# A vision tower with mixture of experts: experts on gathered tokens, a pipelined sorting, and one filling per token in the chain

**Trace summary.** How to read it: one execution, slowest core, us unless ns; L and a number is a source line. 1 busy time by engine, 2 the same in 40 slices (tenths; PEclk the granted TensorE clock), 3 DMA queues, 4 the chain that set the end, 5 groups by cost and what they waited for, 6 DMA issues and landing times. The chain is left out here.

```text
span 11770.0 us, 254544 instructions
## 1 busy us (share of the span) xinstructions
PE 10738.0 (91%) x87568; PEld 6624.3 (56%) x87568; DVE 6264.1 (53%) x17573; ACT 3885.1 (33%) x7109; POOL 3213.6 (27%) x5969
## 2 busy tenths in 40 slices
PE   7999999968888888859989989989969999999999
PEld 5666666645555555536656656656644444444444
DVE  7888888856666666633333333333324444444444
ACT  4555555535555555511111111111102222222222
POOL 4655555535555555510100100100100000000000
PEclk9999999979999999969999999999989999999999
DMA  0000000000000000000000000000000000000000
GB/s 7 12 12 12 12 12 12 12 14 14 15 15 15 15 15 15 15 11 2 2 3 2 2 3 2 2 3 2 2 3 11 9 9 9 9 9 8 8 9 9
DMA packets 324801, 103.56 MB, mean 9 GB/s; under 512 B 301143, under 2 KB 324379, under 8 KB 324379
## 3 DMA queue, kind: packets, MB, share of 16 engines
q1 hardware_dynamic: 323708, 96.32, 3.5%
q10 hardware_dynamic: 672, 0.80, 0.0%
HBM read 57.60 MB, written 65.14 MB: 10 GB/s over the span
## 5 line engine op out<-in xcount | busy, mean ns | idle before, releaser
L642 POOL TENSOR_SCALAR k_rows<-kt,head_mask 64x196 f32<-64x196 f32 x3840 | 1691.8, 457 | 1289.3 <-ACT kt L520 1237.0
L1700 PE MATMUL e_bank<-e_xt,e_w 128*128 128x512 f32 x3136 | 1604.5, 641 | 0.0
L567 DVE TENSOR_REDUCE row_max<-bank 128x8 f32<-128x392 f32 x1024 | 576.1, 563 | 972.3 <-PE bank L446 960.7
L530 ACT COPY probs_t<-bank 128x512 f32<-128x512 f32 x1024 | 600.3, 586 | 1409.0 <-PE bank L457 1384.6
L446 PE MATMUL bank<-k_rows,q_rows 128*64 128x392 f32 x3840 | 1004.1, 547 | 4.7 <-POOL k_rows L642 4.5
L1700 PEld LDWEIGHTS e_bank<-e_xt,e_w 128*128 128x128 f32 x3136 | 558.9, 196 | 788.4 <-issue 786.2
L1748 DVE TENSOR_SCALAR e_hid<-e_bank 128x512 f32<-128x512 f32 x784 | 538.2, 689 | 780.2 <-PE e_bank L1700 761.9
L470 PE MATMUL bank<-v_blk,probs_t 128*64 128x18 f32 x16384 | 925.5, 214 | 1.7 <-DVE oa L593 1.7
L470 PEld LDWEIGHTS bank<-v_blk,probs_t 128*64 128x64 f32 x16384 | 823.5, 138 | 169.2 <-issue 160.2
L1746 ACT ACTIVATE e_hid<-e_bank 128x512 f32<-128x512 f32 x784 | 468.2, 597 | 1275.0 <-PE e_bank L1700 1275.0
L1719 PE MATMUL e_bank<-e_hid,e_w 128*64 128x512 f32 x3136 | 869.1, 633 | 0.0
(11 more groups left out here) (363 smaller groups left out, 18467.3 us busy)
## 6 DMA issues: line engine op xcount, KB each, us to landing
first<-xo SPq DMA_DIRECT2D x256, 49.0 KB
xa<-shifted_in SPq DMA_DIRECT2D x256, 49.0 KB
second<-xo SPq DMA_DIRECT2D x256, 49.0 KB
e_xg<-x_tokens SPq DMA_DIRECT2D x98, 128.0 KB, 2.2
out<-e_res SPq DMA_DIRECT2D x98, 128.0 KB, 2.0
x_tokens<-second SPq DMA_DIRECT2D x112, 85.8 KB
shifted_in<-first SPq DMA_DIRECT2D x112, 36.8 KB
shifted_in<-first SPq DMA_DIRECT2D x16, 224.0 KB
```

The lines of the kernel that those rows point to most:

```text
L530: nc.scalar.copy(probs_t[:, p % 2, :, :].rearrange("p a b -> p (a b)"), ps_pt[p % 2][:, :]).then_inc(pt_ready, 1)
L567: nc.vector.tensor_reduce(row_max[:, p % 2, :], s, AX.X, ALU.max).then_inc(max_ready, 1)
L642: i = nc.gpsimd.tensor_scalar(rows_of(group)[0:C, u, windows, h, :], src_k, head_mask[:, h:h + 1], 1.0, ALU.mult, ALU.mult)
L1700: nc.tensor.matmul(ps_h[n % 4][:, :], w1[:, e, half * P:(half + 1) * P], xt[:, u, :], start=True, stop=True).then_inc(h_psum, 1)
```

**Old kernel.**

| | us |
|---|---|
| time, median of 3 runs (11771.74 to 11774.95) | 11771.95 |
| the profiled execution's own time | 11771.69 |
| span of the profiled execution | 11770.0 |
| TensorE busy in the span | 10738.0 (91%) |
| VectorE busy | 6264.1 (53%) |
| ScalarE busy | 3885.1 (33%) |
| GpSimd busy | 3213.6 (27%) |
| TensorE busy from 8600 us to the end (3170 us) | 3040.75, granted clock 0.94 |
| TensorE busy from 5700 to 8300 us | 2363.71 of 2600, granted clock 0.97 |

**Computes.**

```python
h = _L0_tok_ref(x, ...)            # two Swin blocks; 16 images x 3136 tokens x 64 channels
h = h + _L0_attn_ref(_layernorm(h), ...)   # fast weights: a scan over the tokens of each image
h = h + _L0_ffn_ref(_layernorm(h), ...)    # experts

def _L0_attn_ref(x, ...):
    ...
    def step(carry, xs):           # one token of all images; the parameters change with each token
        cp, cm = carry
        k_t, v_t, q_t, a_t, th_t, e_t = xs
        g = jax.vmap(jax.grad(loss_fn))(cp, k_t, v_t)
        ...
    _, ys = jax.lax.scan(step, (cur_p, cur_m), xs)

def _L0_ffn_ref(h, gate_w, gate_b, w1, b1, w2, b2):     # E = 8 experts, 64 -> 256 -> 64, T = 50176
    C = max(1, math.ceil(1.25 * T / E))                 # 7840 seats per expert
    x = h.reshape(T, D)
    probs = jax.nn.softmax(x @ gate_w + gate_b, axis=-1)
    idx = jnp.argmax(probs, axis=-1)
    prb = jnp.take_along_axis(probs, idx[:, None], axis=1)[:, 0]
    one_hot = jax.nn.one_hot(idx, E)
    pos = (jnp.cumsum(one_hot, axis=0) * one_hot).sum(-1).astype(jnp.int32) - 1
    kept = pos < C
    buf = jnp.zeros((E, C, D)).at[idx, jnp.where(kept, pos, C)].set(x, mode='drop')
    hmid = jax.nn.relu(jnp.einsum('ecd,edf->ecf', buf, w1) + b1[:, None, :])
    ybuf = jnp.einsum('ecf,efd->ecd', hmid, w2) + b2[:, None, :]
    y_tok = ybuf[idx, jnp.minimum(pos, C - 1)] * (prb * kept)[:, None]
    return jnp.nan_to_num(y_tok.reshape(B, L, D), nan=0.0, posinf=10000.0, neginf=-10000.0)
```

**Change tried.** In the fast weights, three of the four unread products in a token step are taken out; the one of 384 columns stays.

The experts part is replaced by three parts. `route` goes through 49 turns of 1024 tokens: it normalises, picks the expert, sorts the 128 rows of each tile by expert with a product by a permutation (`moved`), and stores the sorted rows; a table holds, for each expert and tile, at which seat the tile starts and where its rows lie. `experts` goes through 8 x 8192 seats in 128 groups of 512, all of one expert: VectorE finds the row of each seat in the table, GpSimd gathers the rows, and the two layers run with that expert's weights alone; the answers are stored seat by seat. `combine` gathers each token's answer, in 49 turns of 1024, weighs it, and adds it to the residual. Engines run ahead of each other over turns in all three.

```diff
 def step(g, n):                                   # fast weights, TensorE
-                    if n:
-                        keep_busy(ps_dp, 128)
                     for half, bank in enumerate(h_banks):
                         ...
-                    keep_busy(ps_dp, 128)
                     for at, (half, (r, j, b)) in enumerate((h, image) for h in range(2) for image in images()):
                         ...
                     keep_busy(ps_da, 384)
                     need(pe, dp_ready, q + 1)
                     ...
-                    keep_busy(ps_da, 128)
                     need(pe, dp_pad_ready, q + 1)
...
-def experts(nc, V, x, out):
-    ...
+RT = 8
+ROUTES = TOKENS // (RT * P)
+PER = 4
+REGION = 8192
+SLOTS = E * REGION
+def route(nc, V, x, sorted_rows, table):
+    ...
+        def pe_count(pe, turn):
+            need(pe, pick.sem, turn.g * pick.per + 7)
+            rows = [t[:, :, :].rearrange("p t e -> p (t e)") for t in (choice, choice, less)]
+            for part, (what, row) in enumerate(zip((upto, ones, ones), rows)):
+                i = nc.tensor.matmul(ps_count[:, part * RT * E:(part + 1) * RT * E], what[:, :], row, start=True, stop=True)
+            i.then_inc(count_psum, 1)
+        def pe_sort(pe, turn):
+            ...
+            for t in range(RT):
+                if t % 2 == 0:
+                    need(pe, moved_ready, g * RT + (t + 2))
+                i = nc.tensor.matmul(ps_sorted[u][:, t * C:(t + 1) * C], moved[:, u, t, :], xn[:, turn.r, t, :], start=True, stop=True)
+            i.then_inc(sorted_psum, 1)
+        def dve_pick(dve, turn):                   # 7 operations
+            ...
+        def dve_sit(dve, turn):                    # 20 operations, most with a wait for the one before
+            ...
+            for i in range(3):
+                back = 1 << i
+                c.did(tt(sums[i + 1][:, 4:, :], sums[i][:, 4:, :], sums[i][:, 4 - back:4 + RT - back, :], ALU.add))
+                ...
+        def pool_norm(pool, turn):
+            ...
+            nc.gpsimd.tensor_tensor(rstd[:, :], var[:, :], neghalf[:, :], ALU.pow).then_inc(rstd_ready, 1)
+            ...
+            nc.gpsimd.tensor_tensor(xn[:, turn.r, :, :], xc[:, u, :, :], on_tiles(rstd[:, :], C), ALU.mult).then_inc(xn_ready, 1)
+        def pool_move(pool, turn):
+            ...
+            for t in range(RT):
+                nc.gpsimd.tensor_scalar(moved[:, u, t, :], column[:, :], order[:, u, t:t + 1], None, ALU.is_equal).then_inc(moved_ready, 1)
+            def step(dve, turn):
+                if left(turn, 2):
+                    dve_center(dve, turn.on(2))
+                dve_pick(dve, turn)
+                if left(turn, 2):
+                    dve_var(dve, turn.on(2))
+                dve_share(dve, turn)
+                dve_sit(dve, turn)
+def experts(nc, sorted_rows, answers, table, weights):
+    ...
+        def dve_find(dve, e, turn):
+            ...
+            for t in range(PER):
+                c.did(stt(out=skipped[:, t, :], in0=base[:, e, :], scalar=seat[:, r, t:t + 1], in1=jump[:, e, 1:],
+                          op0=ALU.is_le, op1=ALU.mult, accum_out=sums[:, t:t + 1]))
+            ...
+            after(dve, rows_in[r], turn.quad * 16 * PER)
+            nc.vector.tensor_copy(index[:, r, :], row[:, :]).then_inc(index_ready, 1)
+        def pool_gather(pool, turn):
+            r, g = turn.r, turn.g
+            pool.wait_ge(index_ready, g + 1)
+            after(pool, xt_psum, g - 3)
+            settle(pool)
+            for t in range(PER):
+                nc.gpsimd.indirect_dma_start(rows[:, r, t, :], None, sorted_rows, bass.IndirectOffsetOnAxis(ap=index[:, r, t:t + 1], axis=0),
+                                             bounds_check=TOKENS - 1, oob_is_err=False).then_inc(rows_in[r], 16)
+        def pe_hidden(pe, e, turn):
+            ...
+            for half in range(2):
+                nc.tensor.matmul(ps_h[2 * u + half][:, :], w1[:, e, half * P:half * P + P], xt[:, u, :], start=True, stop=True).then_inc(h_psum, 1)
+        def pe_out(pe, e, turn):
+            ...
+            for t in range(PER):
+                for half in range(2):
+                    i = nc.tensor.matmul(ps_y[u][:, t * C:t * C + C], hid[:, u, half, t * P:(t + 1) * P], w2[:, e, half, :],
+                                         start=(half == 0), stop=(half == 1))
+            i.then_inc(y_psum, 1)
+def combine(nc, x, answers, out, table):
+    ...
+        def pool_gather(pool, turn):
+            ...
+            for t in range(RT):
+                nc.gpsimd.indirect_dma_start(got[:, r, t, :], None, answers, bass.IndirectOffsetOnAxis(ap=index[:, r, t:t + 1], axis=0),
+                                             bounds_check=SLOTS - 1, oob_is_err=False).then_inc(got_in[r], 16)
+        def dve_end(dve, turn):                    # seven operations on 128x512, as before on 128x256
+            ...
```

More of the change, by code:

```diff
@@ L1528, in _, with __init__, on, at @@
                 chunks(pool, chunk)
-def experts(nc, V, x, out):
+class Turn:
+    def __init__(self, quad, r):
+        self.quad, self.r = quad, r
+        self.g, self.half, self.odd = quad * 4 + r, quad * 2 + r // 2, r % 2
+    def on(self, by):
+        return Turn(self.quad + (self.r + by) // 4, (self.r + by) % 4)
+def at(g):
+    return Turn(g // 4, g % 4)
+def known(turn):
+    return isinstance(turn.g, int)
+def need(eng, sem, value):
+    if not isinstance(value, int) or value > 0:
+        eng.wait_ge(sem, value)
+        settle(eng)
@@ L1564, in experts @@
[L1564 to L1571, removed]
@@ new lines, in experts @@
+        seat_rows = sb("seat_rows", [P, PER])
+        skipped = sb("skipped", [P, PER, TILES - 1])
+        sums, row = sb("sums", [P, PER]), sb("row", [P, PER])
+        index = sb("index", [P, 4, PER], I32)
+        rows = sb("rows", [P, 4, PER, C])
+        xt = sb("xt", [C + 1, 2, PER * P])
+        hid = sb("hid", [P, 2, 2, PER * P])
+        res = sb("res", [P, 2, PER, C])
+        prep = sem("prep")
+        rows_in, stored = [sem(f"rows_in{i}") for i in range(4)], [sem("stored0"), sem("stored1")]
@@ L1590, in experts @@
+        xt_psum, xt_ready, h_psum, hid_ready, y_psum, res_ready = [sem(n) for n in (
+            "xt_psum", "xt_ready", "h_psum", "hid_ready", "y_psum", "res_ready")]
+        find = Steps(sem("find"), 4 + PER)
+        index_ready = sem("index_ready")
+        base, jump, _, _ = table
+        answers_of = answers.rearrange("(n p k) c -> n p (k c)", p=P, k=PER)
+        per_expert = REGION // (P * PER)
+        groups = E * per_expert
         with nc.Block() as block:
@@ L1592, in _ @@
             def _(sp):
[L1593 to L1602, removed]
+                sp.wait_ge(loaded, 16 * 4)
             @block.gpsimd
@@ L1664, in pe_xt, with steps @@
-        def pe_xt(pe, group):
-            pe.wait_ge(ln.sem, group.g * ln.per + ln.per)
+                nc.vector.memset(xt[C:C + 1, :, :], 1.0)
+        def steps(eng, step):
+            for e in range(E):
+                quad0 = e * per_expert // 4
+                last = quad0 + per_expert // 4 - 1
+                for r in range(4):
+                    step(eng, e, Turn(quad0, r))
+                with eng.Fori(quad0 + 1, last) as quad:
+                    for r in range(4):
+                        step(eng, e, Turn(quad, r))
+                for r in range(4):
+                    step(eng, e, Turn(last, r))
@@ new lines, in on, with sync_store @@
+        def on(e, turn, by):
+            other = turn.on(by)
+            if not known(other):
+                return e, other
+            return (other.g // per_expert, other) if 0 <= other.g < groups else None
+        def sync_store(sp, turn):
+            u, g = turn.odd, turn.g
+            need(sp, res_ready, g + 1)
+            sp.dma_start(answers_of[bass.ds(g, 1)].rearrange("n p k -> p (n k)"), res[:, u, :, :].rearrange("p k c -> p (k c)")).then_inc(stored[u], 16)
+        def dve_find(dve, e, turn):
+            r, g, c = turn.r, turn.g, find
+            c.start(g)
+            if known(turn) and g % per_expert < 4:
+                after(dve, find.sem, (g - 3) * find.per)
+                c.did(ts(seat[:, r, :], seat_rows[:, :], float(g % per_expert * P * PER), None, ALU.add))
+            else:
+                dve.wait_ge(find.sem, (g - 3) * find.per)
+                c.did(ts(seat[:, r, :], seat[:, r, :], float(4 * P * PER), None, ALU.add))
+            c.wait(dve)
+            for t in range(PER):
+                c.did(stt(out=skipped[:, t, :], in0=base[:, e, :], scalar=seat[:, r, t:t + 1], in1=jump[:, e, 1:],
+                          op0=ALU.is_le, op1=ALU.mult, accum_out=sums[:, t:t + 1]))
+            c.wait(dve)
+            c.did(stt(out=row[:, :], in0=seat[:, r, :], scalar=float(RT), in1=sums[:, :], op0=ALU.mult, op1=ALU.add))
+            c.wait(dve)
+            c.did(ts(row[:, :], row[:, :], jump[:, e, 0:1], None, ALU.add))
```

(171 more changed lines are left out.)

619 lines of the change are left out of this document (331 added, 288 removed).

**Forecast.** TensorE's expert products were taken to bound the last 2938 us; sorting 550, experts 790, combining 540 and 50 us between make 1930 us, 1008 us less. With 70 us from the chain: 10690 us, range 10350 to 11000 us.

**Outcome.** New time over old: 0.9432, so faster.

| | before | after |
|---|---|---|
| time, median | 11771.85 us (4 runs) | 11102.38 us (4 runs, 11101.61 to 11104.26) |
| ratio, 95% interval | | 0.9432 [0.9418, 0.9446] |
| span of the profiled execution | 11770.0 us | 11101.3 us |
| TensorE busy | 10738.0 us (91%) | 9101.4 us (82%) |
| GpSimd busy | 3213.6 us (27%) | 4399.3 us (40%) |

The time fell by 669 us, where 1082 us had been forecast. The page of the changed kernel, the span in 40 slices: TensorE's granted clock in tenths of full speed, the busy share of the DMA engines in tenths, and the bytes moved.

The account below looks back on a forecast made before the run.

Parts of the forecast that it names:

- The experts part: 128 groups of 512 seats in place of 784 pairs of set and expert: 6.2 us a group, 790 us in all.
- the combining: Behind the experts: 49 turns of eight gathers each, 11 us a turn, 540 us.
- The sorting: Ahead of the experts: 49 turns of 1024 tokens, bounded by VectorE, 11 us each, 550 us with set-up.
- the chain: 448 token steps of about 8 us; each of three removed fillings gives about 0.05 us, 70 us in all.
- the time between the parts: 50 us allowed between sorting, experts and combining, within the 1930 us that replace 2938 us.
- One price: Second layer of an experts group: 16 weight loads of 0.192 us, 3.1 us of the group's 5.7 us on TensorE.
- GpSimd's price of a gather: Four gathers a group; 1.3 us each assumed, between GpSimd's 1.007 us operation and a token load's 2.2 us landing.
- The ways to slower: Lower TensorE clock in the chain, 1800 us more, 12500 us; or gathers of 3 us or more; slower: chance 0.06.

**Why the time fell by less than forecast.**

The kernel became faster, 11771.85 to 11102.38 us, for the reason that the prediction named: a part that TensorE bounded for 2938 us, with every token passing all eight experts, gave way to sorting, experts on 128 groups of 512 seats, and combining, together 2321 us. The three removed fillings gave another 45 us. What failed is the size: 10690 us had been forecast, with 11000 us as the upper end, and 412 us of the gain did not come. Two causes, each shown by a run, make up most of that. TensorE's clock stood at 0.50 in the experts part, where the prices had been taken at 0.96: the part took 208 us more than forecast, and raising the clock alone gave 123 us back. And in the combining the tokens without a seat all read their expert's last row: that part took 167 us more, and other rows alone gave 142 us back. The sorting took 66 us more and the chain gave 25 us less; 50 us that had been set for the time between the parts lie within these stretches. Point by point:

- **The experts part, forecast 6.2 us a group and 790 us, took 7.57 us a group and 998 us. This step failed.** The prediction priced TensorE's products from rows of the old part, where the granted clock was 0.96, the upper level of 2.4 GHz nearly throughout, and had no term for another level there. The new part runs at 0.50, 1.2 GHz, from its first product to its last, although TensorE is busy for 970.51 of 992 us. TensorE bounds the part: issuing the hidden products twice left the clock at 0.50, kept TensorE busy for 800 of 800 us and made the time 11533.62 us. The cause was shown by padding the hidden product from 65 to 128 rows with weights of zero, with no product more: the clock rose with the second group to 0.85 on average, TensorE's busy time fell from 970.51 to 630.25 us, and the time to 10979.28 us. The old hidden product had 128 rows; the change dropped the rows of the choice and the padding behind them. A burst of some 40 us of products with 65 rows left the clock at 0.50 as well.
- **One price was too high, which hid part of the miss.** The second layer was priced as sixteen weight loads one after another, 3.1 us. With 128 rows, at the upper level, its sixteen instructions took 1.89 us with their loads beside them, and a whole group about 4.1 us of TensorE where 5.7 us had been priced. That 6.2 us a group came as near to 7.57 us as it did is in part luck.
- The Trainium skill, "TensorE: Matmul & The Clock Gate", section "What's actually happening", says that the throttled state is the default and that activity releases it. The run with 128 rows agrees (0.50, then 1.00 within its second group). The burst with 65 rows does not: TensorE, busy for 10.00 of 10 us by the profile, stayed at 0.50, and the measurement decides.
- **The combining, forecast 11 us a turn and 540 us, took 707 us. This step failed as well.** GpSimd's price of a gather came out (1.0 us and a gap of 0.30 us), though 1.3 us was a guess between rows of other operations. But the prediction put the transfers behind it at nothing. They cost nothing for seven turns, at 11.1 us each. From about 10480 us on a turn took 14.9 us, and the DMA engines went from 0.31 busy at 69 GB/s to 0.92 busy at 50 GB/s. That is after 7.7 turns of 1024 tokens, the 7840 seats of one expert. A token without a seat is sent to its expert's last one, so if nearly all tokens choose the same expert, nearly every later token reads one and the same row. The routing itself was not read out, but the experts part fits: its DMA share was 0.11 to 0.14 from 9660 to 9760 us, about where the third expert's groups lie, and around 0.6 in most other groups, where empty seats all read one row. Sending the tokens without a seat to different rows, and nothing else, made the part 557 us and the time 10960.44 us, with the DMA engines 0.30 busy. Why transfers from one row are slow was not tried. Moving the residual's load to another queue (11099.68 us) and leaving it out (11082.35 us) changed little, so it was neither the order of the queue nor the residual's bytes.
- **The two causes together account for most of the miss.** With both edits, and different rows for the experts' empty seats too, the kernel took 10754.23 us: 348 of the 412 us. In that run the combining took 537 us and the experts part 805 us, where 128 groups of four gathers at 1.3 us would be 666 us. A gather took 1.38 us of GpSimd there, which makes 705 us; over the other 100 us GpSimd mostly waited for TensorE and VectorE, and why was not tried.
- **The sorting, forecast 550 us, took 616 us.** A turn is 12.1 us in place of 11 us. TensorE is at half clock there too (0.52), and VectorE waits for its counts (173.6 us in 49 turns); GpSimd's eight one-hot tiles at 656 ns each were not in the sum. Which of these sets the 66 us was not tried.
- **The chain, forecast 70 us, gave 45 us, from a wrong count and a wrong price.** The forecast was 448 token steps of about 8 us with three fillings of 0.05 us each. The trace has 224 steps of 9.69 us: the copy that runs once a step is there 224 times. With the three fillings put back alone the chain took 3369.5 us, without them 3323.0 us: 0.21 us a step, not 0.15 us. The mechanism was right for two of the three. A product that waited until the filling had run follows its operand sooner, by 0.06 us at one filling (0.33 us after the copy began in place of 0.39 us) and by 0.21 us at another (0.47 in place of 0.68 us); the third gave nothing, as its product waited 0.50 us for its operand with or without it. The doubled count and the low price partly cancelled, which is luck.
- **The ways to slower did not come about.** The clock in the chain stayed at 0.97 with one filling left, and a gather held GpSimd for 1.0 us, not 3 us. The clock did fall, but in the part that the prediction had not suspected.

**What to carry to other kernels.**

A duration from the old part is a price only if the new part runs in the same state: when products change their shape, look at how many rows they fill and forecast at either clock level, and try rows of zero weights, which here added no product and gave 123 us. Full rows alone need not be enough: the sorting's products of 128 rows and 64 columns ran at 0.50 to 0.52, with TensorE busy for some 81 of 100 us. A gather has two prices, the issuing engine's and the transfer's, and the second depends on the addresses; entries that have nothing to read should read different rows, not one. Count the steps of a loop by an instruction that runs once in each.

**What the runs showed of the hardware.**

- TensorE's granted clock stayed at 0.50 through 992 us of nearly gapless work with hidden products of 65 rows. When 63 rows of zero weights were added it rose to 1.00 within two groups and was 0.85 over the part, though TensorE was busy for only 630 of 876 us.
- Gathers of 128 rows of 256 bytes landed after a median of 2.4 us over the combining when tokens without a seat read different rows, and after 13.8 us when they read the same row; the DMA engines were 0.30 and 0.83 busy. GpSimd's own time per gather, a median of 1.0 us, did not show it.
- GpSimd's power on 128x8 elements took 1664 ns, on 128x4 before the change 1007 ns.
